# Value products of two quads at a time, and one output bank instead of two

**Trace summary.** The page is one execution under the profiler, slowest core; times in us unless marked ns, Lnnn a source line. Parts: engine busy times, 40 slices in busy tenths (PEclk is TensorE's granted clock), DMA queues, the critical chain, the costliest instruction groups (busy, mean ns, idle before and its releaser), DMA issues. The chain is left out here.

```text
span 2586.1 us, 37806 instructions
## 1 busy us (share of the span) xinstructions
PE 2527.9 (98%) x12866; PEld 1535.8 (59%) x12866; DVE 1914.1 (74%) x4321; ACT 1410.2 (55%) x2729; POOL 180.9 (7%) x582
## 2 busy tenths in 40 slices
PE   7999999999999999999999999999979999999998
PEld 4545555555555555555555555554368888888887
DVE  6798888888888888888888888887455675557553
ACT  2216666666666666666666666666733233324331
POOL 5000100100101001010010100101100000000000
PEclk9859999999999999999999999999989999999999
DMA  5753303203032030330302303021010110011000
GB/s 176 263 142 135 38 1 38 32 7 38 2 37 36 3 38 3 36 38 1 38 7 32 38 1 38 12 27 71 18 29 25 33 31 11 25 34 33 9 1 17
DMA packets 43640, 103.30 MB, mean 40 GB/s; under 512 B 10384, under 2 KB 25232, under 8 KB 40720
## 3 DMA queue, kind: packets, MB, share of 16 engines
q1 hardware_dynamic: 43456, 100.95, 19.1%
HBM read 72.86 MB, written 36.96 MB: 42 GB/s over the span
## 5 line engine op out<-in xcount | busy, mean ns | idle before, releaser
L665 DVE TENSOR_REDUCE a_part_max<-ps 128x1 f32<-128x512 f32 (+3 forms) x2176 | 1277.7, 639 | 288.7 <-PE ps L745 284.8
L632 ACT ACTIVATE a_probs<-ps 128x512 f32<-128x512 f32 (+3 forms) x2304 | 1128.2, 565 | 619.8 <-PE ps L788 616.6
L788 PE MATMUL ps<-q_stack,k_stack 128*128 128x512 f32 (+3 forms) x2304 | 922.3, 411 | 7.5 <-ACT a_probs L632 5.8
L745 PE MATMUL ps<-k_stack,q_stack 112*128 112x512 f32 (+3 forms) x2304 | 864.9, 399 | 10.9 <-DVE a_part_max L721 5.2
L788 PEld LDWEIGHTS ps<-q_stack,k_stack 128*128 128x128 f32 x2304 | 428.2, 189 | 556.9 <-ACT a_probs L632 469.8
L769 PE MATMUL ps<-a_probs,v_all 128*32 128x512 f32 (+3 forms) x4608 | 592.8, 569 | 0.0
L745 PEld LDWEIGHTS ps<-k_stack,q_stack 112*128 112x128 f32 x2304 | 445.2, 195 | 128.1 <-DVE a_part_max L665 29.4
L1172 PE MATMUL ps<-q_stack,ffn_h 128*128 128x512 f32 x1024 | 400.7, 391 | 0.0
L1172 PE MATMUL ps<-k_stack,ffn_h 128*128 128x512 f32 x1024 | 398.7, 389 | 0.0
L609 POOL TENSOR_SCALAR_AFFINE_SELECT a_probs<-a_probs 128x128 f32<-128x128 f32 x512 | 146.2, 293 | 1692.2 <-ACT a_probs L632 1688.6
L1172 PEld LDWEIGHTS ps<-q_stack,ffn_h 128*128 128x128 f32 x1024 | 192.2, 188 | 40.0
(11 more groups left out here) (82 smaller groups left out, 1129.4 us busy)
## 6 DMA issues: line engine op xcount, KB each, us to landing
q_stack<-qk_parts SPq DMA_DIRECT2D x60, 256.0 KB, 10.8
k_stack<-qk_parts SPq DMA_DIRECT2D x60, 256.0 KB, 12.5
qk_parts<-p_hi SPq DMA_DIRECT2D x8, 1024.0 KB, 4.4
qk_parts<-p_lo SPq DMA_DIRECT2D x8, 1024.0 KB, 7.5
ffn_h<-raw_h SPq DMA_DIRECT2D x2, 4096.0 KB, 15.1
p_xin<-in_x SPq DMA_DIRECT2D x8, 512.0 KB, 8.7
front_x<-in_x SPq DMA_DIRECT2D x8, 512.0 KB, 4.0
attn_rows<-values SPq DMA_DIRECT2D x128, 32.0 KB
```

The source lines that it names most:

```text
L632: nc.scalar.activation(probs[:, n % N_PROBS, c0:TOK], ps[:, PSUM_SCORES + n % N_SCORES, c0:TOK], ACT.Exp, scale=SCALE).then_inc(probs_made, 1)
L665: last = nc.vector.tensor_reduce(part_max[:, sb_, t0 // TOK:t0 // TOK + 1], ps[:, bank, col:col + w - on], AX.X, ALU.max)
L745: mm = nc.tensor.matmul(ps[:, bank, col:col + w], q_st[0:K_MAX, sb_ * P:(sb_ + 1) * P], k_st[0:K_MAX, t0:t0 + w], start=True, stop=True)
L788: nc.tensor.matmul(ps[:, PSUM_SCORES + n % N_SCORES, c0:TOK], k_st[:, kb * P:(kb + 1) * P], q_st[:, j * TOK + c0:(j + 1) * TOK], start=Tru ...
```

**Timings so far.**

| | value |
|---|---|
| median of three runs | 2586.42 us (2586.14 to 2587.32) |
| profiled execution, its own time | 2587.93 us |
| span of its records | 2586.1 us |
| TensorE busy (matmul) | 2527.9 us (98%) |
| VectorE busy | 1914.1 us (74%) |
| ScalarE busy | 1410.2 us (55%) |
| GpSimd busy | 180.9 us (7%) |
| mean granted TensorE clock | 0.982 of full speed |

**Reference program.**

```python
def attention(x, w_q, b_q, w_k, b_k, w_v, b_v, w_o, b_o):   # x: 1 x 4096 x 256
    q = split_heads(x @ w_q + b_q, D_K)                     # 16 heads, D_K = 16
    k = split_heads(x @ w_k + b_k, D_K)
    v = split_heads(x @ w_v + b_v, D_V)
    scores = jnp.einsum('bhsd,bhtd->bhst', q, k) * (1.0 / sqrt(D_K))
    scores = jnp.where(causal, -jnp.inf, scores)
    attn = jax.nn.softmax(scores, axis=-1)
    out = jnp.einsum('bhst,bhtd->bhsd', attn, v)
    return merge_heads(out) @ w_o + b_o

def ffn(x, ...):                                            # 256 -> 1024 -> 1024 -> 1024 -> 256
    h = silu(tlin(x, w1)) * tlin(x, w2)
    h = gelu(tlin(h, h1)); h = gelu(tlin(h, h2))
    return tlin(h, w3)

x = x + layernorm(attention(layernorm(x), ...))
x = x + layernorm(ffn(layernorm(x), ...))
```

**Change tried.** The value products of two quads are issued one after the other, after the scores of every second quad, instead of one quad's after the scores of every quad. The banks for maxima are four (3 to 6) instead of three. The output has one bank (7): the second half of a head follows the first in it, quarter by quarter, so ScalarE copies the four quarters of the first half one at a time, when each is complete, and the second half in one copy, five copies a head instead of two. The copies are placed before the third exponential of a quad instead of after its last. The store of a half waits for all its copies. The core of the diff:

```diff
@@
+COPIES = CB + 1
@@
 PSUM_SCORES, N_SCORES = 0, 3
-PSUM_SIDE, N_SIDE = 3, 3
-PSUM_OUT = 6
+PSUM_SIDE, N_SIDE = 3, 4
+PSUM_BITS = 6
+PSUM_OUT = 7
 N_PROBS = 12
@@
-        def bank_free(h, n):
-
-            if not is_last(h):
-                return side_index(h, n) - (N_SIDE - 1)
-            same = [m for m in range(n % N_SIDE, n, N_SIDE) if unit_kept(SIDE[m][1], h)]
-            return side_index(h, same[-1]) + 1 if same else side_index(h, n)
-
-        def side_bank(n):
-            return PSUM_SIDE + n % N_SIDE
+        def side_bank(index):
+            return PSUM_SIDE + index % N_SIDE
@@ ScalarE: copy_out
-                    nc.scalar.activation(values_sb[rows, half], ps[rows, PSUM_OUT + half], ACT.Copy
+                    nc.scalar.activation(values_sb[rows, half], ps[rows, PSUM_OUT], ACT.Copy
                                          ).then_inc(out_copied, 1)
@@ ScalarE: head
                                 wait(act, values_made, h * NQ + (g - 2))
+                            if c == CB // 2:
+                                if g == 1 and h > 0:
+                                    copy_out(h - 1, 1, slice(0, P), NQ)
+                                for turned in range(CB):
+                                    if g == CB * (NT - turned) + 1:
+                                        copy_out(h, 0, slice(turned * Q4, (turned + 1) * Q4), g - 1)
                             nc.scalar.activation(probs[:, n % N_PROBS, c0:TOK],
                                                  ps[:, PSUM_SCORES + n % N_SCORES, c0:TOK],
                                                  ACT.Exp, scale=SCALE).then_inc(probs_made, 1)
-                        if g == 1 and not is_first(h):
-                            copy_out(h - 1, 1, slice(0, P), NQ)
-
-
-                        if g == CB * (NT - CB + 1) + 1 and is_last(h):
-                            copy_out(h, 0, slice(P - Q4, P), g - 1)
-                        if g == LATER_QUADS + 1:
-                            copy_out(h, 0, slice(0, P - Q4 if is_last(h) else P), g - 1)
@@ TensorE: values
-                        wait(pe, out_copied, h * 2 - 1)
-                    if tile_of(g, CB - 1) == (1, CB - 1, 0):
-                        wait(pe, out_copied, h * 2)
+                        wait(pe, out_copied, h * COPIES)
+                    for c in range(CB):
+                        if g == CB * (NT - c):
+                            pe.wait_ge(out_copied, h * COPIES + (CB - c))
                     pe.wait_ge(probs_made, h * TILES + (g + 1) * CB)
...
-                        mm = nc.tensor.matmul(ps[c * Q4:(c + 1) * Q4, PSUM_OUT + half, c0:TOK],
+                        mm = nc.tensor.matmul(ps[c * Q4:(c + 1) * Q4, PSUM_OUT, c0:TOK],
@@ TensorE: head
-                                make(unit, side_bank(m), h, u, side_index(h, m), bank_free(h, m))
+                                make(unit, side_bank(side_index(h, m)), h, u, side_index(h, m), side_index(h, m) - (N_SIDE - 1))
...
-                        if g > 0:
-                            values(h, u, g - 1)
-                        elif not is_first(h):
-                            values(h - 1, 1 - u, NQ - 1)
+                        if g % 2 == 0:
+                            for before in (2, 1):
+                                if g > 0:
+                                    values(h, u, g - before)
+                                elif h > 0:
+                                    values(h - 1, 1 - u, NQ - before)
...
                 heads_written_out(head)
+                values(H - 1, 1, NQ - 2)
                 values(H - 1, 1, NQ - 1)
```

More of the change, by code:

```diff
@@ L418 @@
 NU = len(SIDE)
-assert NU % N_SIDE == 0 and TILES % N_PROBS == 0 and TILES % N_SCORES == 0
+assert TILES % N_PROBS == 0 and TILES % N_SCORES == 0
 def last_tile(unit):
@@ L430 @@
 N_EARLY = sum(unit[0] == "max" and last_tile(unit[2]) < NT - 1 for unit in FIRST_UNITS[:-1 - HEAD_START // 2])
-assert len(FIRST_UNITS) % N_SIDE == 0
 N_FIRST = len(FIRST_UNITS)
@@ L538, in load_rows, with store @@
                                      ).then_inc(rows_loaded, 16)
-                def store(h, half, columns, copies):
-                    hold(sp, out_copied, h * 2 + copies, passed)
+                def store(h, half, columns, copied):
+                    hold(sp, out_copied, h * COPIES + copied, passed)
                     store_values(sp, attn_d, den_d, values_sb, h, half, columns, stored)
@@ L572, in head @@
                     if not is_first(h):
-                        store(h - 1, 1, range(CB), 2)
+                        store(h - 1, 1, range(CB), CB + 1)
                     for n, (_, (kind, ahead, half)) in enumerate(SIDE):
@@ L580, in head @@
                     if not is_last(h):
-                        store(h, 0, range(CB), 1)
+                        store(h, 0, range(CB), CB)
                 for half in range(2):
@@ L587, in _ @@
                 load_rows(0, 0, FIRST_UNITS.index(("turn", 0, 0)))
-                heads(sp, head)
+                heads_written_out(head)
                 store(H - 1, 0, [CB - 1], 1)
@@ L592, in _ @@
                 load_attention(sp, attn_d, den_d, front, ffn_tile(0), front_loaded)
-                store(H - 1, 0, range(CB - 1), 2)
+                store(H - 1, 0, range(CB - 1), CB)
                 sp.wait_ge(ffn_loaded, 16 * (len(consts) + 1))
@@ L702, in set_exact @@
                     dve.wait_ge(bits_turned, 1)
-                    chain.link(nc.vector.tensor_reduce(bits_one[:], ps[0:1, PSUM_SIDE, 0:P], AX.X, ALU.max))
+                    chain.link(nc.vector.tensor_reduce(bits_one[:], ps[0:1, PSUM_BITS, 0:P], AX.X, ALU.max))
                     chain.link(nc.vector.tensor_scalar(exact[:], bits_one[:], 0.0, None, ALU.is_equal))
@@ L716, in head @@
                         mine = left.get((unit[1], half_of(unit))) if unit[0] == "max" else None
-                        use(unit, side_bank(n), h, side_index(h, n), chain, mine)
+                        use(unit, side_bank(side_index(h, n)), h, side_index(h, n), chain, mine)
                         if mine and mine[0] == 0:
@@ L757, in values @@
                     if g == 0:
-                        if is_first(h):
+                        if h == 0:
                             pe.wait_ge(v_done, NT * CB // 2 + CB // 2)
-                        wait(pe, out_copied, h * 2 - 1)
-                    if tile_of(g, CB - 1) == (1, CB - 1, 0):
-                        wait(pe, out_copied, h * 2)
+                        wait(pe, out_copied, h * COPIES)
+                    for c in range(CB):
+                        if g == CB * (NT - c):
+                            pe.wait_ge(out_copied, h * COPIES + (CB - c))
                     pe.wait_ge(probs_made, h * TILES + (g + 1) * CB)
@@ L802, in head @@
                             pe.wait_ge(bits_made, 1)
-                            nc.tensor.matmul(ps[0:1, PSUM_SIDE, 0:P], any_bits[:], ident[:], start=True,
+                            nc.tensor.matmul(ps[0:1, PSUM_BITS, 0:P], any_bits[:], ident[:], start=True,
                                              stop=True).then_inc(bits_turned, 1)
```

**Predicted.** TensorE was taken to set the pace in steady attention, busy 299.60 of 300 us. From 2586 us, 86 us of pairing gain came off and 32 us for VectorE stalls and ScalarE copies went on: 2532 us, range 2502 to 2572 us.

**Outcome.** New time over old: 0.9842, so faster.

| | before | after |
|---|---|---|
| median | 2586.87 us (2586.14 to 2587.52, 4 runs) | 2545.80 us (2545.42 to 2546.90, 4 runs) |
| ratio | | 0.9842, 95% interval 0.9825 to 0.9859 |
| span of the profiled execution | 2586.1 us | 2543.7 us |
| TensorE busy | 2527.9 us | 2469.1 us |
| VectorE busy | 1914.1 us | 1891.8 us |

The account below looks back on a forecast made before the run.

Parts of the forecast that it names:

- The gain of a pair: TensorE in attention: 0.30 us saved for each of 288 pairs of quads, 86 us in all.
- a switch in and out: TensorE between score or maximum products and value products: every second switch removed, about 0.20 us each.
- the overlap of the two quads: Value products on TensorE run back to back: the second quad overlaps some 0.10 us of the first.
- VectorE's stalls: TensorE's longer stretch of scores and maxima: stalls put at 0.06 us a pair, 17 us given back.
- the strongest way to a slower kernel: VectorE bursts stall TensorE 0.4 us a pair, 115 us against 86 gained: about 2615 us; slower by over 0.2%: 0.09.
- the term that was mis-sized: ScalarE's five copies a head instead of two: 0.2 to 0.4 us stall each, about 15 us over 48 more.
- a term that was missing: Last head: given no term of its own; the 0.30 us gain was counted for 16 heads of 36 quads.

**Why the prediction was right, and which of its terms were off.**

A quad is four tiles of 128 keys by 512 queries, and a head has 36 of them; a pair is two quads, named by its first one (g), and timed from the first score product of quad g to that of quad g+2.

**The outcome and its main cause.** The kernel became 41 us faster (2545.80 against 2586.87 us, ratio 0.9842, 0.9825 to 0.9859), where 2532 us was predicted, in a range of 2502 to 2572. The main cause is the one forecast: TensorE sets the pace in attention, and making the value products of two quads in one go costs it 0.34 us less per pair of quads. With that alone undone (one quad of values at a time, the new banks and copies kept) the kernel took 2587.06 us. But it holds only with the fourth bank for maxima: with the pairing alone, on the old three banks, the kernel took 2630.12 us, 42 us slower than before. There the weight loads of the maximum products waited 186 us of 1200 for VectorE, against 8 us in the changed kernel. The change is two things of which neither gains by itself.

**The gain of a pair.** The prediction took 0.20 us for a switch in and out and guessed 0.10 us for the overlap of the two quads, 0.30 together. The starts in the traces give 0.087 us in (0.321 against 0.234 between neighbours), 0.104 us out (0.338), and 0.138 us of overlap (2 x 0.996 against 1.854 us): 0.33 us, and ten of thirteen pairs without a copy were 0.33 to 0.36 us shorter. The step was right and its size low by a tenth. By the Trainium skill, "TensorEngine Tiling (Array Packing)", section Key Properties, a change of the tiling mode drains TensorE; the value products use 32 columns and the others 128, and the 0.19 us in and out agree with such a cost, though the runs don't separate a drain from other costs of the switch.

**VectorE's stalls.** The prediction charged 0.06 us a pair (17 us) for VectorE falling behind in the longer stretch, and named this as the strongest way to a slower kernel, at 2615 us. With four banks the stalls cost nothing net, but they did not vanish. All 8 us of these waits between 300 and 1500 us sit in one place of a head, the pair g = 7, in which VectorE also closes a set of maxima. From the timeline of the changed kernel:

```profile
1032.10 4.27 DVE L656 TENSOR_REDUCE a_part_max<-ps 128x1 f32<-128x512 f32 x7
...
1032.84 0.19 PEld L736 LDWEIGHTS ps<-k_stack,q_stack 112*128 112x128 f32 x1 [0.39 <-DVE a_part_max L656]
...
1033.44 0.19 PEld L736 LDWEIGHTS ps<-k_stack,q_stack 112*128 112x128 f32 x1 [0.30 <-DVE a_part_max L656]
```

That pair took 6.37 us, and 6.06 with one quad of values at a time on the same four banks, where a gain of 0.34 would have made it 5.72: 0.65 us a head, about 10 us over fifteen heads, went to VectorE. The fourth bank without pairing had given as much at the same place (the pairs g = 5 and 7 were 0.66 us shorter than before), so against the kernel before nothing of it is left. With three banks the danger was real: 186 us of such waits in 1200, and 2630 us. So the warning was sound as a mechanism; what the prediction did not say is that the fourth bank decides it.

**The copies: the term that was mis-sized.** The prediction gave five copies of 0.2 to 0.4 us each, about 15 us over what two had cost. In the changed kernel the five pairs with a copy (g = 1, 21, 25, 29, 33) are 0.37, 0.54, 0.68, 0.70 and 0.43 us longer than a gain of 0.34 would have left them: 2.7 us a head, 41 us over fifteen heads, nearly half of what the pairing gives. The reason shows in the timeline of the changed kernel:

```profile
1083.91 0.98 ACT L632 ACTIVATE a_probs<-ps 128x512 f32<-128x512 f32 x2 [1.83 <-PE ps L780]
...
1084.91 0.59 ACT L614 ACTIVATE values<-ps 32x512 f32<-32x512 f32 x1
...
1085.53 2.83 ACT L632 ACTIVATE a_probs<-ps 128x512 f32<-128x512 f32 x6
...
1086.18 0.38 PE L780 MATMUL ps<-q_stack,k_stack 128*128 128x256 f32 x1 [0.26 <-ACT a_probs L632]
```

ScalarE is idle for 1.83 us while TensorE makes values, and then has eight exponentials and the copy in one stretch. Eight exponentials take about 4 us, as long as TensorE's stretch, so there is no room for 0.59 us more: three score banks fill up, and TensorE waits. On average ScalarE had time to spare (207 of 300 us busy), and in the order with one quad of values at a time the same copies cost 0 to 0.20 us each, and there it was the value products that waited for them (25 us of 1200), for the one output bank. Pairing had moved the slack to a place where the copy did not stand. By the Trainium skill, "PSUM — Partial Sum Buffer", section Engine vs sequencer instructions, ScalarE's and VectorE's queues are strictly first in, first out; the traces agree, as the third exponential above started at 1085.53 us, when the copy of 0.59 us before it was done. With the copies put ahead of ScalarE's wait for the quad's first score product, where the idle time is, the kernel took 2514.69 us, 31 us less than the change (26 us in the first fifteen heads, 5 in the last). Putting them before the first exponential but behind that wait gave 2536.80 us only, because the idle time lay before the wait. Giving them to VectorE gave 2555.53 us, because VectorE had no room either (pair g = 21 rose from 6.35 to 6.91 us); only the pair with few maxima got most of its gain back (4.95 to 4.63 us). That TensorE waited for the single output bank itself is excluded by the records of the changed kernel: none of its 57 copies between 300 and 1500 us was waited for, and the copy above ended at 1085.50 us, 2.3 us before the next value products started (1087.82).

**The last head: a term that was missing.** The prediction multiplied the gain by all 16 heads. The last head has few maxima, ScalarE sets its pace, and the change lengthened it from 99.1 to 105.2 us, where a share of the gain (-3 us) had been counted. Three things come together, and the traces tell them apart.

First, in two stretches of 3.4 us the granted clock fell from the higher of its levels (2.4 GHz) to the lower (1.2 GHz), after waits for ScalarE had left TensorE idle again and again (14.40 of 16.2 us busy before the first fall, 8.09 of 9.6 us before the second). With the quarter copies of the other heads given to VectorE, the last head was made just as in the changed kernel, the clock did not fall in it, and it took 102.0 us: the falls cost about 3.2 us. Second, the copies in ScalarE's queue: with the copies ahead of the wait, again with no fall, the head took 99.9 us, 2.1 us less. The remaining 0.8 us are the pairing's: value products of two quads hold TensorE for 1.85 us, while three full score banks feed ScalarE for about 1.5, and the pairs g = 11 to 15 went from 5.22 to 5.43 us, while g = 3 and 5, still full of maxima, were shorter. One of the stretches at the lower clock, from the windows view of the kernel after, and its value products, which took 3.19 us instead of 1.92:

```profile
1796.00:1799.90 3.90, 3.83 (x17) 0.88 (x17) 0.00 (x0) 1.38 (x4) 0.29 (x1) 0.56 0.54 163
```

```profile
1796.79 3.19 PE L761 MATMUL ps<-a_probs,v_all 128*32 128x512 f32 x16
```

With the last head unpaired the kernel took 2540.22 us and that head 100.1 us, with no fall of the clock in it. Of the other kernels only the one with the copies before the first exponential, but behind the wait, had falls inside this head, two as well (104.9 us). What exactly tips the clock was not tried.

**The sum again.** Gain of pairs without a copy, 4.3 us a head; loss of those with one, 1.0 us; together -3.2 us a head over fifteen heads, -49 us; last head +6 us: -43 us (-41 by the medians), where -54 us were forecast. That the prediction came within 14 us is in part luck, as its errors went both ways: its gain was low by 9 us of 95 and its net price for VectorE high by 17 us, against copies low by some 26 us and a last head low by 9 us. These leave 2 us open.

**What to carry to other kernels.**

When work on the bounding engine is made in longer batches to save switches, count for each engine that feeds on it the banks it needs to run through the longer pause and the longer burst; the average busy share says nothing on that, and here a fourth bank for maxima stood between 42 us lost and 41 us gained, though the banks and copies alone changed nothing. Put an engine's extra work (a copy, a flush) where the new order leaves it idle, and ahead of the wait that the idle time sits on, not behind it. Treat stages in which another engine sets the pace, such as a last head without look-ahead work, apart.

**What the runs showed of the hardware.**

The four value products of a quad, of 32 columns each, start within 21 ns (7 ns apart), and their second records begin 0.433 us after the last of them. A following quad's start 0.409 us after the last of these records, while a product of 128 columns starts only 0.522 us after it. That is 0.11 of the 0.14 us of overlap. Copying 32 partitions by 512 took ScalarE 0.59 us, about what it needs for all 128 partitions (0.61 us for the whole copy in the kernel before), so copying by quarters costs nearly four times the engine time. On VectorE a quarter took 0.69 us; no run here has its whole copy. And a granted clock that fell for 3.4 us showed up as a pair of quads of 7.6 us, where the same pair in the same order took 6.1 without the fall.
